# ScalarE takes the state columns and an inner order is rearranged in a selective scan; attention gets its query norms from VectorE and loops on over the query chunks

### What does this kernel compute?

```python
def _stage(x, i, ...):                       # run twice, then "out + residual"
    # batch norm, leaky relu, layer norm -> un
    xz = un @ W_in[i];  xm, z = xz[..., :E], xz[..., E:]      # E = 256, N = 16, L = 4096
    xm = silu(causal_depthwise_conv(xm) + conv_b[i])          # 4 taps
    dbl = xm @ W_xp[i]
    dt = softplus(dbl[..., :R] @ W_dt[i] + b_dt[i])
    dA = exp(dt[..., None] * A)
    dBx = dt[..., None] * Bm[:, :, None, :] * xm[..., None]
    def step(h, inp):
        dA_t, dBx_t, C_t = inp
        h = dA_t * h + dBx_t
        return h, einsum('ben,bn->be', h, C_t)
    y = (scan of step) + Dp[i] * xm
    return u + (y * silu(z)) @ W_out[i]

def _L1_attn_ref(inputs, ...):               # B, S, D = 4, 4096, 128
    q2 = sum(Q * Q, -1);  k2 = sum(K * K, -1)
    dist2 = q2[:, :, None] + k2[:, None, :] - 2.0 * (Q @ K.T)
    attn = softmax(exp(-dist2), axis=-1)
    return attn @ V
# then t + top-2-of-8 mixture of experts on layernorm(t)
```

### Which lines change?

In the scan layer the `kept` copies and the small `history` copies go from VectorE to ScalarE. ScalarE issues the half decay of the next state at the start of a step instead of near its end. The scaled columns come before the visit to the other function tables, two of them inside it. Both halves of `gated` run at step 11 instead of 11 and 12, `leaky` at 9, `square` at 13. TensorE does its sums ahead of the convolution's second half, the gate and the step products, and both halves of `back` together.

```diff
-PE_AT = dict(dbl=0, conv=((0, 0, 0), (1, 0, 1), (1, 0, 2), (2, 0, 3), (2, 1, 0), (3, 1, 1), (3, 1, 2), (4, 1, 3)),
-             gate=5, step=6, turn_x=8, turn_rows=9, back=(10, 10), out=12, centre=12, var=14, first_sums=3)
-ACT_AT = dict(rows=0, sums=2, visit=5, turned=9, leaky=10, square=12, spread=13, rstd=14,
+PE_AT = dict(dbl=0, turn_rows=1, conv=((1, 0, 0), (1, 0, 1), (2, 0, 2), (2, 0, 3), (3, 1, 0), (3, 1, 1), (4, 1, 2), (4, 1, 3)),
+             gate=5, step=6, turn_x=9, back=10, out=12, centre=12, var=14, first_sums=3)
+ACT_AT = dict(rows=0, turned_rows=1, sums=2, visit=5, leaky=9, turned_x=9, history=12, square=13, spread=13, rstd=14,
...
-DVE_AT = dict(step_x=8, gated=(11, 12), residual=13, statistics=14, normed=15)
+DVE_AT = dict(step_x=8, gated=11, residual=13, statistics=14, normed=15)
...
+                def keep(t, g):
+
+                    act.wait_ge(S["scan_done"], OPEN + t * PAIRS + (g + 1) * GROUP * HALVES)
+                    at = (t * N + g * GROUP) % WRING
+                    act.copy(kept[:, g * GROUP * HALVES:(g + 1) * GROUP * HALVES],
+                             work[:, at:at + GROUP, :, CH - 1].rearrange("p g h -> p (g h)")).then_inc(S["kept"], 1)
...
                         if ahead[0] < end:
                             decays(*ahead)
+                        if nxt[1] not in TURNED and nxt[0] < end:
+                            half_decay(*nxt)
+                        if m == 0 and q:
+                            keep(t - 1, N // GROUP - 1)
+                        elif m and m % GROUP == 0:
+                            keep(t, m // GROUP - 1)
...
-                        if nxt[1] not in TURNED and nxt[0] < end:
-                            half_decay(*nxt)
...
-                def keep(t, g):
-
-                    dve.wait_ge(S["scan_done"], OPEN + t * PAIRS + (g + 1) * GROUP * HALVES)
-                    at = (t * N + g * GROUP) % WRING
-                    dve.tensor_copy(kept[:, g * GROUP * HALVES:(g + 1) * GROUP * HALVES],
-                                    work[:, at:at + GROUP, :, CH - 1].rearrange("p g h -> p (g h)")).then_inc(S["kept"], 1)
```

```diff
-                            mm(bank[k % 3][:, :], KTs[:, k * P:(k + 1) * P], part(QTs, c), start=True, stop=False)
-                            mm(bank[k % 3][:, :], onesb[:, :], part(q2b, c), start=False,
-                               stop=True).then_inc(S["scores_ready"], 1)
...
+                        pe.wait_ge(S["scores_shifted"], OPEN + max(g - 2, 0))
+                        mm(bank[g % 3][:, :], KTs[:, k * P:(k + 1) * P], part(QTs, c), start=True,
+                           stop=True).then_inc(S["scores_ready"], 1)
+                        if g >= VALUES_LATER:
+                            values(*divmod(g - VALUES_LATER, KT))
...
+                        act.wait_ge(S["scores_shifted"], OPEN + g + 1)
+                        go(e1[:, g % ERING, :], e1[:, g % ERING, :], ACT.Exp, bias=nk2[:, k:k + 1],
+                           scale=2.0).then_inc(S["inner_exp_done"], 1)
+                        if g >= 1:
+                            outer_exp(g - 1)
...
+                def shift(c, k):
+
+                    g = c * KT + k
+                    dve.wait_ge(S["scores_ready"], OPEN + g + 1)
+                    dve.wait_ge(S["probs_ready"], OPEN + max(g - ERING + 1, 0))
+                    dve.tensor_tensor(e1[:, g % ERING, :], bank[g % 3][:, :], part(q2h, c),
+                                      ALU.add).then_inc(S["scores_shifted"], 1)
```

More of the change, by code:

```diff
@@ L443, in conv @@
                             pe.wait_ge(S["var_ln"], OPEN + t + 1)
-                        elif t not in FIRST and h == 1:
-                            pe.wait_ge(S["rows_ready"], OPEN + t)
+                        elif t not in FIRST:
+                            pe.wait_ge(S["brow_ready" if h else "rows_ready"], OPEN + t)
                     last = mm(conv_bank(t, h)[:, :], w_cv[:, k, h * P:(h + 1) * P], un_at(t, k),
@@ L481, in turn_x, with turn_rows @@
                     last.then_inc(S["dtx_turned"], 1)
-                def turn_rows(t):
+                def turn_rows(t, end):
                     if t in FIRST:
@@ L487, in turn_rows @@
                     else:
-                        pe.wait_ge(S["dtx_copied"], OPEN + t * 2 + 1)
+                        pe.wait_ge(S["normed_ready"], OPEN + min(t + 2, end))
+                        pe.wait_ge(S["y_done"], OPEN + max(t - 2, 0) * HALVES)
                     pe.wait_ge(S["rows_ready"], OPEN + t + 1)
@@ L524, in back @@
                     pe.wait_ge(S["sums_copied"], OPEN + t * HALVES + h + 1)
[L525 to L531, removed]
+                    if has2:
+                        pe.wait_ge(S["dtx_copied"], OPEN + (t + 2) * 2 + h + 1)
+                    elif h == 0:
+                        pe.wait_ge(S["resid_done"], OPEN + t)
                     else:
@@ L556, in ssm @@
                             dbl(t + 1, end)
-                        if has1 and m == AT["step"]:
-                            step(t + 1, 0)
-                            step(t + 1, 1)
                         if has1 and m == AT["turn_rows"]:
[L561 to L565, removed]
+                            turn_rows(t + 1, end)
                         for at, h, k in AT["conv"]:
@@ L570, in ssm @@
                             turn_back(*nxt, 1)
[L571 to L579, removed]
                         if q and m < 2:
@@ L586, in ssm @@
                             gather(t, m - 2)
-                        if q and m == AT["back"][1]:
+                        for at, h, k in AT["conv"]:
+                            if has2 and m == at and h == 1:
+                                conv(t + 2, h, k)
+                        if has1 and m == AT["gate"]:
+                            gate(t + 1, 0, has2)
+                            gate(t + 1, 1, has2)
+                        if has1 and m == AT["step"]:
+                            step(t + 1, 0)
+                            step(t + 1, 1)
+                        if has1 and m == AT["turn_x"]:
+                            turn_x(t + 1, 0)
+                            turn_x(t + 1, 1)
+                        if q and m == AT["back"]:
+                            back(t - 1, 0, has1)
                             back(t - 1, 1, has1)
+                        if q and m == AT["out"]:
+                            project(t - 1)
                         if has3 and m == AT["centre"]:
@@ L614, in _ @@
                         step(t0, h)
-                    turn_rows(t0)
+                    turn_rows(t0, end)
                     for i in range(2):
@@ L775, in ssm @@
                             decays(*ahead)
+                        if nxt[1] not in TURNED and nxt[0] < end:
[4 more added lines that the diff above has]
+                            keep(t, m // GROUP - 1)
                         if has1 and m == AT["rows"]:
                             rows(t + 1)
+                        if has1 and m == AT["turned_rows"]:
+                            turned_rows(t + 1)
                         if q and m == AT["sums"]:
                             copy_sums(t - 1)
+                        for at, n, b in AT["scaled"]:
+                            of = t if at < n else t + 1
+                            if m == at and of < end:
+                                scale(of, n, b)
                         if has1 and m == AT["visit"]:
@@ L784, in ssm @@
                                     silu_x(t + 2, h)
+                            for n, b in AT["visit_scaled"]:
+                                scale(t, n, b)
                             for h in range(HALVES):
@@ L787, in ssm @@
                             soft_visit(t + 1)
-                        if has1 and m == AT["turned"]:
+                        elif m == AT["visit"]:
+                            for n, b in AT["visit_scaled"]:
+                                scale(t, n, b)
+                        if has3 and m == AT["leaky"]:
+                            leaky(t + 3)
+                        if has1 and m == AT["turned_x"]:
                             for i in range(2):
                                 turned_x(t + 1, i)
-                            turned_rows(t + 1)
-                        if has3 and m == AT["leaky"]:
-                            leaky(t + 3)
+                        if has3 and m == AT["history"]:
+                            history(t + 3)
+                        if has1 and m == AT["spread"]:
+                            spread(t + 1)
                         if has3 and m == AT["square"]:
                             square(t + 3)
-                        if has1 and m == AT["spread"]:
-                            spread(t + 1)
                         if has3 and m == AT["rstd"]:
                             rstd(t + 3)
-                        if nxt[1] not in TURNED and nxt[0] < end:
-                            half_decay(*nxt)
[L802 to L805, removed]
```

(68 more changed lines are left out.)

140 lines of the change are left out of this document (61 added, 79 removed).

### What does the profiler show before the change?

One profiled execution on the slowest core, in us unless ns is written; L12 is line 12 of the kernel. 1 busy time (PEld: TensorE's weight loads), 2 busy tenths in 40 slices (PEclk: granted clock), 3 DMA queues, 4 the chain that ended last, 5 costly groups with the idle time before them and its releaser, 6 DMA issues. The chain is left out here.

```text
span 3120.7 us, 35463 instructions; the slowest of 8 cores (3112.2 to 3120.7 us)
## 1 busy us (share of the span) xinstructions
PE 2336.6 (75%) x10537; PEld 1450.0 (46%) x10537; DVE 2451.2 (79%) x2651; ACT 1975.5 (63%) x3462; POOL 2017.7 (65%) x1074
## 2 busy tenths in 40 slices
PE   4677677776777777777777777767677776799999
PEld 2445455454544454454444544553445445433332
DVE  3888889888898888898888988992988899543334
ACT  2766667676776667766677766753767676455541
POOL 0777778777787877787777877881878688500000
PEclk9888888888988889888998889877888888899999
DMA  4655555555555555555555555641755455000000
GB/s 129 165 124 122 120 123 137 132 119 123 123 139 127 125 117 136 132 125 129 118 135 134 122 119 124 146 112 33 174 131 124 116 135 120 19 1 0 0 1 14
DMA packets 80126, 337.52 MB, mean 108 GB/s; under 512 B 10664, under 2 KB 12864, under 8 KB 58944
## 3 DMA queue, kind: packets, MB, share of 16 engines
q1 hardware_dynamic: 79936, 335.26, 45.8%
HBM read 292.24 MB, written 42.99 MB: 107 GB/s over the span
## 5 line engine op out<-in xcount | busy, mean ns | idle before, releaser
L1061 POOL TENSOR_TENSOR hc<-work,bc_ring 128x1024 f32<-128x1024 f32 x640 | 1509.7, 2359 | 532.4 <-DVE work L920 476.1
L920 DVE TENSOR_TENSOR_SCAN work<-work,kept,bank 128x512 f32<-128x512 f32 x770 | 967.3, 1262 | 66.3 <-PE bank L501 44.3
L516 PE MATMUL bank<-ident,hc 128*128 128x128 f32 x5120 | 739.3, 295 | 32.2 <-POOL hc L1061 31.9
L516 PEld LDWEIGHTS bank<-ident,hc 128*128 128x128 f32 x5120 | 663.3, 155 | 211.7 <-issue 169.0
L739 ACT ACTIVATE work<-dt_s,A_s 128x512 f32<-128x512 f32 x880 | 592.8, 709 | 8.9 <-DVE kept L927 8.4
L920 DVE TENSOR_TENSOR_SCAN work<-bank,kept,bp 128x512 f32<-128x512 f32 x350 | 444.0, 1269 | 183.0 <-ACT bank L749 183.0
L1051 POOL TENSOR_TENSOR bp<-dtx,bc_ring 128x512 f32<-128x512 f32 x400 | 509.6, 1274 | 98.3 <-DMA bc_ring<-bc_rows_dram 97.3
L501 PE MATMUL bank<-ident,scaled 128*128 128x128 f32 x1920 | 306.0, 293 | 302.6 <-DVE work L920 220.8
L501 PEld LDWEIGHTS bank<-ident,scaled 128*128 128x128 f32 x1920 | 230.0, 149 | 418.9 <-issue 234.5
L724 ACT ACTIVATE scaled<-dtx_T,B_T 128x256 f32<-128x256 f32 x960 | 422.0, 495 | 0.0
L749 ACT ACTIVATE bank<-dt_s,A_s 128x512 f32<-128x512 f32 x400 | 272.8, 682 | 129.7 <-DVE work L920 128.0
(11 more groups left out here) (195 smaller groups left out, 2524.7 us busy)
## 6 DMA issues: line engine op xcount, KB each, us to landing
bc_ring<-bc_rows_dram SPq DMA_DIRECT2D x160, 1024.0 KB, 7.6
bc_ring<-bc_rows_dram SPq DMA_DIRECT2D x80, 768.0 KB, 6.5
bc_rows_dram<-xp_rows SPq DMA_DIRECT2D x40, 1024.0 KB, 7.8
bc_ring<-bc_rows_dram SPq DMA_DIRECT2D x80, 512.0 KB, 5.0
XS<-in_x_dram SPq DMA_DIRECT2D x32, 256.0 KB, 7.3
work<-in_x_dram SPq DMA_DIRECT2D x2, 2048.0 KB, 18.9
XO<-in_x_dram SPq DMA_DIRECT2D x1, 2048.0 KB, 9.2
bc_ring<-in_x_dram SPq DMA_DIRECT2D x1, 2048.0 KB, 27.5
```

What stands on the lines that cost most here:

```text
L516: last = mm(y_bank[h][:, b * P:(b + 1) * P], hc[:, g % HRING, h, b * P:(b + 1) * P], ident[:, :], is_transpose=True, start=n == 0 and b == ...
L920: dve.tensor_tensor_scan(slot, decay, update, kept[:, k:k + 1] if t % NJ else zero_c, ALU.mult, ALU.add).then_inc(S["scan_done"], 1)
L1061: TT(hc[:, g % HRING, :, :], work[:, g % WRING, :, :], spread_row(t, c_row(n)).rearrange("p (o c) -> p o c", o=1).to_broadcast([P, HALVES, ...
```

### How long did it take before?

| what | value |
|---|---|
| measured, median of 3 runs | 3164.67 us (3118.96 to 3214.94) |
| profiled execution, its own time | 3122.5 us |
| its span, slowest core | 3120.7 us |
| granted TensorE clock, mean over the cores | 0.882 to 0.892 |
| TensorE busy (matmul) | 2336.6 us, 75% |
| VectorE busy | 2451.2 us, 79% |
| ScalarE busy | 1975.5 us, 63% |
| GpSimd busy | 2017.7 us, 65% |
| `kept` copies on VectorE | 320, 344.7 us busy |

### What was expected?

The prediction took VectorE, then GpSimd at about 50.5 us a tile, to bound the scan layer and TensorE the attention; 3120 - 290 (scan layer) - 60 (attention) = 2770 us, range 2690 to 2900 us.

### Did it help?

New time over old: 0.8326, so faster.

Some executions of either kernel run some per cent longer with the cores of one die at a lower granted clock, and every time from here on is of an execution without that. The kernel after takes 2611.86 to 2612.08 us, the kernel before 3118.96 and 3127.85 us; the ratio is 0.8326, 95% interval 0.8223 to 0.8429. In the profiled executions the span falls from 3120.7 to 2610.0 us, by 511 us.

What follows compares the result with a forecast made beforehand.

Steps and rivals of the forecast that it cites:

- The attention saves about 60 us: Attention: without the bf16 matmul and type switch a key tile of 2.23 us takes about 1.75; 128 tiles save about 60.
- The copies cost about 8 us of VectorE's stream in a tile: Scan layer: eight column copies of 1.1 us leave VectorE, about 8 us of its stream per tile; ScalarE takes them.
- The new order should take most of the 6.7 us wait: Scan layer: the new order removes most of VectorE's 6.7 us wait per tile for a half decay.
- GpSimd at 50.5 us and the couplings will give some of it back: Scan layer: of up to 14 us per tile, GpSimd's limit and engine couplings return some, leaving 8.4 us, a 57 us tile.
- the term of 290 us: Scan layer: 40 tiles at 8.4 us make 336 us, counted as 290 because tiles at stage ends have other limits.
- The way to a slower kernel: Scan layer: ScalarE's copies await the newest scan, VectorE loses 11 us more per tile than saved; near 3210 us, chance 0.03.

### Why the prediction of 2770 us was wrong

It said much faster, which held, but it forecast 350 us of gain and a range down to 2690 us, and the kernel gained 511 us and took 2612 us.

**The main cause of the measured outcome** is in the scan layer: a ring of waits at steps 12 and 13 of each tile but the last three of a stage. VectorE's second gated product came one step too late; TensorE's projection waited 5.3 us for it with the centring behind; ScalarE's square waited 9.4 us for the centring, with the half decay behind; VectorE waited 6.7 us for the half decay. Two numbers, both gated products at step 11 and the square at step 13, took the kernel from 2953 to about 2748 us, once the column copies were on ScalarE. The three waits, summed over 600 us, fell with them from 46.2 to 13.2 us (TensorE), from 70.0 to 1.3 us (ScalarE) and from 61.9 to 0.9 us (VectorE). That is 205 of 511 us, the largest part; neither of the two numbers was tried alone. The other parts: the copies taken off VectorE 169 us (172 us when put back in the new order); TensorE's gate and step products behind the sums of their step 84 us alone, 77 us on top of the two numbers; the attention 64 us. With the four parts at 205, 169, 77 and 64 us the sum is 515 us, against 511 us measured. The other 4 us are a balance: issuing the half decay early costs 30 us, and the rest of the rearrangement gives most of that back.

**"The attention saves about 60 us": right.** With the old attention in the new kernel the time was 63.5 us more. TensorE was full there at full clock, so the removed matmul of 0.39 us and 0.12 us around it came off in full, from 2.23 to 1.72 us for a key tile.

**"The copies cost about 8 us of VectorE's stream in a tile": the mechanism right, the size in the sum too large.** The copies alone gave 169 us, a mean of 4.2 us in each of 40 tiles. Of what they freed, part came back as VectorE's other waits, which rose from 68 to 114 us in the same 600 us. This is the giving back that the prediction spoke of, and it hung on the ring: in the tiles at the stage's end, which lack it, the copies' move gave 7.3 and 9.8 us. Why a four-column copy takes 1.1 us was left without a reason in the prediction. It waits for the GpSimd operation in flight: 312 of 320 copies began while one ran and ended 0.01 to 0.04 us behind it, and written as a reduction in the same place it took 148 ns instead of 1025 ns, and the kernel came back from 2784 to 2614 us. The Trainium skill, "SBUF — State Buffer", section "Who interferes with whom", says that VectorE's copies can take a port pair shared with GpSimd, that the one that comes second waits until the other is done, and that a reduction on this chip never contends. By that rule the copies would end with the operation under way and the reductions would not wait, and both traces agree: 0.01 to 0.04 us behind it for the copies, 0.13 to 0.17 us in all for each of the 320 reductions.

**"The new order should take most of the 6.7 us wait": right, and it was counted too low afterwards.** The whole order gave 2953 - 2676 = 277 us, 6.9 us a tile, where VectorE's waits for a half decay came to 202.0 us in the whole kernel before. The wait was seen, but only as one that "stood behind ScalarE's own wait"; that it went back to TensorE and from there to VectorE itself was not followed, nor was the loss at the visit to the other function tables, where TensorE's gate product waits for ScalarE and VectorE's next update stands behind it.

**"GpSimd at 50.5 us and the couplings will give some of it back": the step that failed.** The prediction had up to 14 us a tile, let 5.6 us of that be given back, and so came to 8.4 us; of the 336 us that this makes in 40 tiles it counted 290, for the tiles at the start and end of a stage. Measured, a full tile went from 64.1 to 52.4 us, 11.7 us less, so only 2.3 us of the 14 were given back, and the tile came within 2 us of GpSimd's own work of 50.5 us. The whole scan layer gave 511 - 64 = 447 us, where 40 full tiles would give 468 us: the ends of the stages cost 21 us and not 46. Of the 157 us that the term of 290 us missed, some 132 are thus the couplings and some 25 the ends. Both discounts were guesses with no row behind them, while the floor of 50.5 us was right. Engines whose idle time is a ring of waits on each other can all be nearly full once it is open: in 600 us of the kernel after, GpSimd is busy 571 us and VectorE 555 us.

**The way to a slower kernel**, that ScalarE would lose its lead to the copies' waits for the newest scan, did not come: in the kernel after, ScalarE stood idle ahead of the 320 copies for 20.6 us in all.

A theory made after the result fell too. Issuing the half decay earlier, which takes it from behind the square, gained nothing in the old order (2980 against 2953 us) although VectorE's wait for it vanished; TensorE still stood 46.8 us in 600 us waiting for the gated product and passed the delay on. In the new order the early half decay costs 30 us (2612 against 2582 us with it late), so part or all of the 27 us may be its own price. A possible reason is that ScalarE then waits for scans with its step behind it, 14.1 against 2.5 us in 600 us; what else goes into the 30 us stays open.

### What carries over to other kernels?

When engines with programs in order hold each other in a ring, follow the longest wait back from engine to engine until it reaches the engine that waited, and try to mend the ring there first; here taking the last wait away gained nothing. What such a ring is worth is at most the distance to the busiest engine's own work per tile; here 11.7 us came of the 13.6 us between a full tile of 64.1 us and GpSimd's 50.5 us. A discount below that needs a row that shows what it is for. A tiny operation that takes a microsecond is waiting for something: compare its end with the ends of the other engines' operations before moving it, since another form of the same operation may be free.

### What did the runs show of the hardware that was not expected?

A VectorE copy between two SBUF tiles of 4 columns took 0.14 to 2.08 us in the kernel before: 0.14 to 0.17 us where no GpSimd operation ran, and else until the one that ran had ended; the reduction over one element took 0.13 to 0.17 us at every one of 320 places; ScalarE's copy took 0.18 to 0.20 us.

TensorE's pause made the ring longer than its waits. Granted clock (the value behind the five busy times, in front of the DMA share) in the kernel before, in the pause and in the projection and sums right after it:

```profile
1215.00:1220.60 5.60, 0.34 (x5) 0.10 (x2) 5.60 (x8) 2.87 (x6) 4.22 (x4) 0.91 0.56 116
1220.60:1224.20 3.60, 3.60 (x5) 1.43 (x6) 1.13 (x1) 0.00 (x0) 1.88 (x1) 0.50 0.77 193
1224.20:1226.00 1.80, 1.80 (x10) 1.80 (x9) 0.00 (x0) 0.00 (x0) 0.00 (x0) 0.50 0.00 0
```

After 5.3 us with almost nothing to do TensorE had 0.50 of its full clock, its level of 1.2 GHz. The projection's four matmuls took 3.78 us in place of the 1.98 us that they took with both gated products at step 11, and the sums 1.91 us in place of 1.04 us, nearly all inside the time for which VectorE waited. The mean of one projection matmul fell from 1.04 to 0.62 us with those two numbers; in the kernel after it is 0.85 us, so there the clock is not won back in full. The Trainium skill, "TensorE: Matmul & The Clock Gate", section "What's actually happening", gives 1.2 GHz as the clock of an idle array; the trace agrees.
